# A test-time-training audio block: the gradient sweep over pairs of tiles, and queries from the stored transposed input

## The edit

The sweep steps over 48 pairs of tiles. A stage of a pair fills one PSUM bank with two halves of 256 columns, and ScalarE and VectorE work on both halves in one instruction. Keys and the first layer have a bank each, instead of 512 columns of a shared one. Silu's slope is built from Silu(z), Silu(-z) and Tanh(z/2), and several results are written back to PSUM. The two sums of the bias gradients move from VectorE to GpSimd. Queries are no longer computed in the sweep: the transposed, split input is stored in DRAM (250 KB a tile, where the queries took 125 KB), loaded in the block sweep as the stationary operand, and multiplied by [Wq W0new | Wq], 512 columns, so the block sweep's transposes and splits of the queries are gone. Wq W0new is computed once between the sweeps.

```diff
-POOL, STATS, AGGR, RSTD, NORM, X_T, LAYER0, LAYER1, BACK1, GRAD0 = -1, 1, 2, 2, 3, 4, 5, 6, 7, 8
+PAIRS = NJ // 2
+TAP, STAT, NORM, CUR, BACK = -3, -2, -1, 0, 1
+AHEAD = TAP
...
-    q_dram = nc.dram_tensor("q_dram", (B, TOKENS, D), F32, kind="Internal").ap()
+    xt_dram = nc.dram_tensor("xt_dram", (B, NJ, 128, 2 * KT * TOK), F32, kind="Internal").ap()
...
-            for t in range(NJ):
+            for t in range(AHEAD, PAIRS):
                 step(Step(0, t))
             with engine.Fori(1, B - 1) as b:
-                for t in range(NJ):
+                for t in range(PAIRS):
                     step(Step(b, t))
-            for t in range(NJ):
+            for t in range(PAIRS):
                 step(Step(B - 1, t))
-            for t in range(GRAD0):
-                step(Step(B, t))
+            step(Step(B, 0))
...
@@ gpsimd, each step @@
+                    if s.has(BACK):
+                        po.wait_ge(dz1_ready, s.n(BACK))
...
+                        po.tensor_tensor(dz_sum[:, 1], dz_sum[:, 1], dz1[:, :, :], ALU.add).then_inc(summed1, 1)
+                    if s.has(TAP):
+                        i = s.at(TAP)
+                        h = hbuf[:, 2 * i:2 * i + 2, :]
+                        po.wait_ge(pooled, s.n(TAP))
...
+                        po.tensor_tensor(h, pool[:, 4 * i:4 * i + 4:2, :], blur_w[:, 0], ALU.mult).then_inc(tok_ops, 1)
...
+                        po.tensor_tensor(h, h, tap2[:, :, :], ALU.add).then_inc(tok_ops, 1)
+                    if s.has(BACK):
+                        po.wait_ge(dz0_ready, s.n(BACK))
...
+                        po.tensor_tensor(dz_sum[:, 0], dz_sum[:, 0], dz0[:, :, :], ALU.add).then_inc(summed0, 1)
...
@@ scalar, each step @@
+                    if s.has(CUR):
+                        k = s.slot(CUR, 2)
+                        act.wait_ge(z0_filled, s.n(CUR))
...
+                        nc.scalar.activation(s0[:, :, :], pair(p_z0), ACT.Silu).then_inc(s0_ready, 1)
...
+                        nc.scalar.activation(n0[:, k], pair(p_z0), ACT.Silu, scale=-1.0)
+                        nc.scalar.activation(t0[:, k], pair(p_z0), ACT.Tanh, scale=0.5).then_inc(gates0_ready, 1)
+                    if s.has(BACK):
+                        act.wait_ge(dz1t_filled, s.n(BACK))
...
+                        nc.scalar.copy(dz1_t[:, :, HI], turned(p_z1)).then_inc(dz1th_ready, 1)
+                    if s.has(BACK):
+                        k = s.slot(BACK, 2)
+                        act.wait_ge(diff_ready, s.n(BACK))
...
+                        nc.scalar.activation(rdiff[:, 0, :], diff[:, 0, :], ACT.Identity, scale=rate[:, k, 0, :])
+                        nc.scalar.activation(rdiff[:, 1, :], diff[:, 1, :], ACT.Identity,
+                                             scale=rate[:, k, 1, :]).then_inc(rdiff_ready, 1)
+                    if s.has(CUR):
+                        k = s.slot(CUR, 2)
+                        act.wait_ge(u_ready, s.n(CUR))
+                        nc.scalar.activation(rate_t[:, :, :], p_v[0:TOK, :, D:D + 1], ACT.Tanh,
+                                             bias=half_bias[:, :], scale=0.5).then_inc(tanh_ready, 1)
+                        act.wait_ge(tanh_ready, s.n(CUR))
+                        nc.scalar.add(rate[:, k], rate_t[:, :, :], 1.0).then_inc(rate_ready, 1)
+                        act.wait_ge(x1t_filled, s.n(CUR))
...
+                        nc.scalar.copy(x1_t[:, :, HI], turned(p_z0)).then_inc(x1th_ready, 1)
                     if s.has(NORM):
+                        k, r, i = s.slot(NORM, 2), s.slot(NORM, 3), s.at(NORM)
                         act.wait_ge(shift_ready, s.n(NORM))
...
+                        nc.scalar.activation(xn[:, r, 0, :], hbuf[:, 2 * i, :], ACT.Identity, scale=rstd[:, k, 0:1],
+                                             bias=shift[:, k, 0:1])
+                        nc.scalar.activation(xn[:, r, 1, :], hbuf[:, 2 * i + 1, :], ACT.Identity,
+                                             scale=rstd[:, k, 1:2], bias=shift[:, k, 1:2]).then_inc(xn_ready, 1)
+                    if s.has(CUR):
+                        act.wait_ge(z1_filled, s.n(CUR))
...
+                        nc.scalar.activation(pair(p_dx), pair(p_z1), ACT.Silu).then_inc(s1_ready, 1)
+                    if s.has(NORM):
+                        act.wait_ge(xt_filled, s.n(NORM))
...
+                        nc.scalar.copy(x_t[:, s.slot(NORM, 2), :, HI], turned(p_k)).then_inc(xth_ready, 1)
+                    if s.has(CUR):
+                        k = s.slot(CUR, 2)
+                        nc.scalar.activation(p_v[0:TOK, :, 0:D], pair(p_z1), ACT.Silu, scale=-1.0).then_inc(n1_ready, 1)
+                        nc.scalar.activation(pair(p_z1), pair(p_z1), ACT.Tanh, scale=0.5).then_inc(t1_ready, 1)
+                        act.wait_ge(rate_ready, s.n(CUR))
+                        act.wait_ge(t1_ready, s.n(CUR))
+                        for a in range(2):
+                            m = p_z1[0:TOK, a * D:(a + 1) * D]
+                            last = nc.scalar.activation(m, m, ACT.Identity, scale=rate[:, k, a, :], bias=rate[:, k, a, :])
+                        last.then_inc(m1_ready, 1)
...
@@ vector, each step @@
+                    if s.has(TAP):
                         pool_rows(s)
+                    if s.t == AHEAD and isinstance(s.b, int) and s.b == 0:
+                        setup()
+                    if s.has(STAT):
+                        i = s.at(STAT)
+                        dve.wait_ge(tok_ops, s.n(STAT) * TOK_OPS)
+                        for a in range(2):
+                            nc.vector.bn_stats(stats[:, a, :], hbuf[:, 2 * i + a, :]).then_inc(stats_ready, 1)
+                    if s.has(CUR):
+                        dve.wait_ge(s0_ready, s.n(CUR))
+                        dve.wait_ge(k_filled, s.n(CUR))
...
+                        nc.vector.tensor_tensor(x1[:, s.slot(CUR, 2)], pair(p_k), s0[:, :, :],
+                                                ALU.add).then_inc(x1_ready, 1)
+                    if s.has(STAT):
+                        dve.wait_ge(stats_ready, 2 * s.n(STAT))
...
+                    if s.has(BACK):
+                        dve.wait_ge(dz1th_ready, s.n(BACK))
+                        low_turned(dz1_t, p_z1).then_inc(dz1t_ready, 1)
+                    if s.has(STAT):
+                        for a in range(2):
+                            last = nc.vector.bn_aggr(mv[:, a, :], stats[:, a, :])
+                        last.then_inc(mv_ready, 1)
+                    if s.has(CUR):
+                        dve.wait_ge(v_filled, s.n(CUR))
+                        dve.wait_ge(x1_ready, s.n(CUR))
+                        nc.vector.tensor_tensor(u[:, :, :], x1[:, s.slot(CUR, 2)], p_v[0:TOK, :, 0:D],
                                                 ALU.subtract).then_inc(u_ready, 1)
+                    if s.has(BACK):
+                        dve.wait_ge(dx_filled, s.n(BACK))
+                        dve.wait_ge(rdiff_ready, s.n(BACK))
+                        nc.vector.tensor_tensor(pair(p_dx), rdiff[:, :, :], pair(p_dx), ALU.add).then_inc(back_ready, 1)
+                    if s.has(CUR):
+                        dve.wait_ge(x1th_ready, s.n(CUR))
+                        low_turned(x1_t, p_z0).then_inc(x1t_ready, 1)
+                    if s.has(BACK):
+                        k = s.slot(BACK, 2)
+                        dve.wait_ge(back_ready, s.n(BACK))
+                        dve.wait_ge(gates0_ready, s.n(BACK))
+                        nc.vector.scalar_tensor_tensor(out=pair(p_dx), in0=n0[:, k], scalar=-1.0, in1=pair(p_dx),
+                                                       op0=ALU.add, op1=ALU.mult).then_inc(e0_ready, 1)
+                        dve.wait_ge(e0_ready, s.n(BACK))
...
+                        nc.vector.scalar_tensor_tensor(out=dz0[:, :, :], in0=t0[:, k], scalar=1.0, in1=pair(p_dx),
+                                                       op0=ALU.add, op1=ALU.mult).then_inc(dz0_ready, 1)
+                    if s.has(STAT):
+                        k = s.slot(STAT, 2)
+                        dve.wait_ge(rstd_ready, s.n(STAT))
...
+                        nc.vector.scalar_tensor_tensor(out=shift[:, k, :], in0=mv[:, :, 0], scalar=-1.0,
+                                                       in1=rstd[:, k, :], op0=ALU.mult,
+                                                       op1=ALU.mult).then_inc(shift_ready, 1)
+                    if s.has(CUR):
+                        dve.wait_ge(s1_ready, s.n(CUR))
...
+                        nc.vector.tensor_tensor(diff[:, :, :], u[:, :, :], pair(p_dx), ALU.add).then_inc(diff_ready, 1)
+                    if s.has(NORM):
+                        dve.wait_ge(xth_ready, s.n(NORM))
+                        low_turned(x_t[:, s.slot(NORM, 2)], p_k).then_inc(xt_ready, 1)
+                    if s.has(CUR):
+                        dve.wait_ge(n1_ready, s.n(CUR))
+                        dve.wait_ge(diff_ready, s.n(CUR))
```

(133 more changed lines are left out.)

628 lines of the change are left out of this document (196 added, 432 removed).

## The program it belongs to

```python
def _lmm(Ws, bs, x):
    for i in range(L):                       # L = 2
        x = x + jax.nn.silu(x @ Ws[i] + bs[i])
    return x
...
keys = x @ Wk
queries = x @ Wq
values = x @ Wv
alr = (jax.nn.sigmoid(x @ Wlr + blr) * MAX_ALR).reshape(-1)
...
gWs, gbs = jax.grad(loss_fn)((Ws, bs))       # loss: mean((_lmm(keys) - values)**2) * alr, summed over tokens
def adamw_step(p, g):
    return p * (1.0 - LR * WD) - LR * g / (jnp.sqrt(g * g) + EPS)
retrieved = _lmm(nWs, nbs, queries)
...
h = _L0_tok_ref(x, L0_tok_blur_kernel)       # max over 2 rows, blur of 3 taps, stride 2
h = h + _L0_attn_ref(_layernorm(h, axis=-1), ...)
h = h + _L0_ffn_ref(_layernorm(h, axis=-1), ...)   # 8 experts, 3 products each
return h
```

## Baseline

| | kernel before |
|---|---|
| time, median of 3 | 2880.26 us (2878.0 to 2880.73) |
| profiled execution, its own time | 2877.51 us |
| its span in the profile | 2875.7 us |
| TensorE (PE) busy | 2626.7 us, 91% |
| TensorE weight loads (PEld) | 2275.3 us, 79% |
| VectorE (DVE) busy | 1958.9 us, 68% |
| ScalarE (ACT) busy | 1591.8 us, 55% |
| GpSimd (POOL) busy | 699.3 us, 24% |
| same, from 300 to 900 us: PE, DVE, ACT, POOL | 494.9, 497.3, 227.0, 301.0 us of 600 |
| same, from 1400 to 2400 us: PE, DVE, ACT, POOL | 1000.0, 626.3, 663.3, 111.1 us of 1000 |
| mean granted TensorE clock, 300 to 900 and 1400 to 2400 us | 0.96 and 1.00 of full speed |

### One profiled run, no edit

One profiled execution on the slowest core, in us unless ns is written; L12 is line 12 of the kernel. 1 busy time (PEld: TensorE's weight loads), 2 busy tenths in 40 slices (PEclk: granted clock), 3 DMA queues, 4 the chain that ended last, 5 costly groups with the idle time before them and its releaser, 6 DMA issues.

```text
span 2875.7 us, 49135 instructions
## 1 busy us (share of the span) xinstructions
PE 2626.7 (91%) x15720; PEld 2275.3 (79%) x15720; DVE 1958.9 (68%) x4423; ACT 1591.8 (55%) x3141; POOL 699.3 (24%) x1082
## 2 busy tenths in 40 slices
PE   4888787787889569999999999999999999999998
PEld 3666666676667459898989889888989898989887
DVE  5988797787998766566666656665656565666654
ACT  2433343333444346666666666666666666666665
POOL 6545454544553231101101011010101111011000
PEclk8999999999999779999999999999999999999999
DMA  3111111111110221110001010101011110101000
GB/s 110 58 65 49 56 61 47 65 45 52 61 44 30 87 82 37 33 36 23 30 26 47 26 48 26 48 26 47 27 41 33 37 36 29 34 17 43 23 23 15
DMA packets 79575, 123.65 MB, mean 43 GB/s; under 512 B 3963, under 2 KB 72362, under 8 KB 77354
## 3 DMA queue, kind: packets, MB, share of 16 engines
q1 hardware_dynamic: 79354, 120.87, 12.9%
HBM read 59.42 MB, written 36.86 MB: 33 GB/s over the span
## 4 chain that ended last, share of the span: by engine, by line
PE 63%; POOL 1%; issue 1%; DVE 0%; DMA 0%; SPq 0%; ACT 0%; ACTq 0%; DVEq 0%; POOLq 0%
PE p L1459 55%; PE p_z L1459 5%; PE p_t L1465 2%; PE p_z L1515 1%; POOL ffn_w L1220 0%; DMA qin<-q_dram 0%; PE p_z L1529 0%; POOL rstd L1203 0%; POOL feat L1214 0%; POOL var_eps L1198 0%; SPq L1169 0%; PE p L1465 0%; DVE rs L1418 0%; DVE ffn_w L1442 0%; PE p_z L1525 0%
## 5 line engine op out<-in xcount | busy, mean ns | idle before, releaser
L1459 PE MATMUL p<-ffn_w,h2s 128*125 128x256 f32 x4608 | 603.2, 283 | 2.2 <-DVE h2s L1332 2.2
L1459 PEld LDWEIGHTS p<-ffn_w,h2s 128*125 128x125 f32 x4608 | 576.4, 186 | 19.4 <-DVE h2s L1332 3.0
L1459 PE MATMUL p<-h1s,ffn_w 128*128 128x500 f32 x2304 | 563.5, 393 | 1.0 <-DVE h1s L1332 1.0
L1459 PE MATMUL p<-xt_use,ffn_w 128*128 128x500 f32 x2304 | 561.2, 392 | 0.0
L1332 DVE TENSOR_TENSOR h2s<-h2f,h2s 128x500 fp32r<-128x500 f32 x384 | 262.5, 684 | 437.4 <-ACT h2s L1240 436.2
L1459 PEld LDWEIGHTS p<-xt_use,ffn_w 128*128 128x128 f32 x2304 | 426.6, 189 | 80.4
L1459 PEld LDWEIGHTS p<-h1s,ffn_w 128*128 128x128 f32 x2304 | 419.5, 188 | 76.4 <-DVE h1s L1332 1.2
L1235 ACT ACTIVATE h2f<-p,bn_shift,bn_scale 128x500 f32<-128x500 f32 x384 | 295.3, 769 | 319.0 <-PE p L1459 319.0
L1332 DVE TENSOR_TENSOR h1s<-h1f,h1s 128x500 fp32r<-128x500 f32 x384 | 261.0, 680 | 216.4 <-ACT h1s L1240 214.2
L1325 DVE SCALAR_TENSOR_TENSOR acc<-p,gate,acc 125x256 f32<-125x256 f32 x768 | 329.8, 475 | 37.2 <-PE p L1459 32.8
L1235 ACT ACTIVATE h1f<-p,bn_shift,bn_scale 128x500 f32<-128x500 f32 x384 | 295.3, 769 | 46.6 <-PE p L1459 46.6
(11 more groups left out here) (209 smaller groups left out, 3983.8 us busy)
## 6 DMA issues: line engine op xcount, KB each, us to landing
xt_use<-xt_new SPq DMA_DIRECT2D x24, 1000.0 KB, 10.4
h_dram<-hbuf SPq DMA_DIRECT2D x24, 500.0 KB
q_dram<-qbuf SPq DMA_DIRECT2D x96, 125.0 KB
qin<-q_dram SPq DMA_DIRECT2D x96, 125.0 KB
res<-h_dram SPq DMA_DIRECT2D x96, 125.0 KB
out_dram<-acc SPq DMA_DIRECT2D x24, 500.0 KB
rows<-in_x_dram SPq DMA_DIRECT2D x8, 1250.0 KB
rows<-in_x_dram SPq DMA_DIRECT2D x8, 1000.0 KB
```

Of the source, the lines that this page charges most:

```text
L1459: last = mm(dst, left(h, k), right(g, k), start=start and n == 1, stop=stop and n == 3 * KT, skip_group_check=True)
```

## On the chip

Change in run time: -8.4%.

The kernel after takes 2637.5 us (median; 2636.39 to 2638.85), against 2880.16 us before: a ratio of 0.9159, 95% interval 0.9143 to 0.9175, or 243 us less. The forecast was 2712 us with a range of 2660 to 2780, so the direction was right and the gain was 1.4 times as large as forecast (168 us).

A forecast was written before the change was run, and what follows sets the result against it. TensorE's queue was taken to bound the gradient sweep: 2880 us, less 196 us there, plus 28 us given back (23 in the block sweep, some 5 for the extra product and longer first steps), gives 2712 us, range 2660 to 2780.

The forecast's parts named there:

- TensorE's queue sets the pace: Gradient sweep before: TensorE's in-order queue bounds it, working about 8.3 us of a 9.16 us tile, longest wait 0.84 us.
- 0.2 us of waits: Gradient sweep after: an allowance of 0.4 us a pair on top of 15.3 us of TensorE work, giving 15.7 us.
- the split of the 512-column product: Gradient sweep: one product of 1.65 us becomes two of 256 columns, 0.98 us each, adding 0.31 us a tile.
- The border stalls: Gradient sweep: TensorE stands about 10 us per batch border for late rows, 7 x 10.2 us; earlier loads should remove this.
- The price in the block sweep: Block sweep: two transposes go (0.43 us), the first retrieval product grows (1.65 for 0.98); net +0.24 us, 96 times, 23 us.
- The rival, a slower kernel by single buffers for a pair: Gradient sweep: ScalarE and VectorE chain no longer hidden; 20 us a pair, kernel 2918 us; chance of slower 0.04.

## Afterwards

### Why the direction was right and the gain too small

**The main cause.** In the kernel before VectorE set the pace of the gradient sweep, at 8.9 us a tile; in the kernel after TensorE does, at 6.37 us a tile, and waits for nobody. Six runs show it, by their totals and by the step from one tile to the next, read away from the five jumps at which the sweep's hardware loop over the middle batches goes back to its head:

| kernel | time against its base | us a tile |
|---|---|---|
| before | | 8.9 |
| before, TensorE's query product taken away | 7 us less | 9.1 |
| before, the two bias-gradient sums moved from VectorE to GpSimd | 77 us less | 8.3 |
| before, both of these | 107 us less | 8.3 |
| before, GpSimd's pooling cut to 8 columns, so that it no longer stretches VectorE's operations | 97 us less | 7.9 |
| after | | 6.37 |
| after, the query product given back to TensorE | 60 us more | 6.9 |
| after, the two sums given back to VectorE | 1.5 us more, within the spread | 6.4 |

Before the change only what relieved VectorE made a tile shorter, and after it only what loaded TensorE made one longer. GpSimd is not the one: it stood 292 of 600 us waiting for VectorE, and with more work the kernel became faster. VectorE's work fell from 497 us of 600 (8.0 us a tile) to 403.5 of 560 (4.6 us a tile): one instruction for a pair costs 0.68 us where two of a tile cost 0.41 us each, the sums moved, the gates of silu are put together in fewer VectorE steps, and the operations that used to have both inputs in SBUF (all but the pooling of rows and one of two columns) now have one in PSUM and are no longer stretched. Of the 280 us that the sweep lost, the shorter tiles make about 225 us; the other 55 us are stalls at the jumps of the loop, told below.

**The step that failed: that TensorE's queue sets the pace, with 8.3 us of work in a tile of 9.16 us.** The prediction took the tile's period and subtracted only the longest wait shown, 0.84 us. What was left still held TensorE's other waits for VectorE, 0.17 and 0.23 us in the same tile. In the run with GpSimd's pooling cut to 8 columns, the same TensorE program ran a tile in 7.91 us with 0.44 us of wait shown: less than 7.5 us of work. Without the query product (0.81 us in that run, start to start) that is 6.66 us, and the kernel after needs 6.37 us. The prediction arrived at 7.65 us and then added 0.2 us of waits: 1.5 us a tile too much, about 140 us over 96 tiles. That the total missed by only 75 us is luck. The sum has no term for the start and the end of the sweep, which take 60 of the 672 us after, and it priced the block sweep 19 us too low. It met the 952 us of the sweep before only because a tile longer than most (9.16 us for 8.9) and seven stalls in the place of five stood in for the start and the end there.

A full VectorE stood in the same profile: 497 us busy of 600, no lower than TensorE's 495 us. Its operations of 0.41 us start 0.33 us apart, as in these two rows of the kernel before, and apart from the jumps hardly an idle time lies between them except one of 0.8 us a tile behind a copy of ScalarE:

```profile
433.38 0.41 DVE L716 SCALAR_TENSOR_TENSOR g<-p_kz,s 125x256 f32<-125x256 f32 x1
433.71 0.41 DVE L721 TENSOR_TENSOR x<-p_kz,s 125x256 f32<-125x256 f32 x1
```

A product that TensorE issues while VectorE is the one awaited costs nothing: with the sums moved, a tile took 8.26 us in the mean with the query product and 8.26 us without it.

**A term that was mis-sized: the split of the 512-column product, +0.31 us a tile.** The lengths of TensorE's rows overlap: six products of 256 columns are shown as 0.98 us but the next group starts 0.71 to 0.82 us later. Start to start, the 512-column product of the kernel before took 1.49 us, from 437.06 us to the row behind it:

```profile
438.55 0.28 PE L871 MATMUL p_kz<-bias,bias_on 128*125 128x256 f32 x1
```

Of the two of 256 columns that replace it the first layer's took 0.80 and 0.71 us in the two tiles of a pair (407.98 to 408.78, 408.90 to 409.61) and the keys' 0.72 us (a pair's twelve matmuls in 1.43 us): the split cost nothing.

**The border stalls: gone, as forecast, for another reason.** The prediction laid 10 us at each of 7 batch borders to late rows. With the sweep's loop written out and the loads unchanged, VectorE's stalls vanished and the sweep ended 55 us earlier. They belonged to the 5 jumps back to the loop's head, where VectorE stood 7.4 and 4.0 us with nothing to wait for; their price was 55 us, where the prediction had 71. The kernel after keeps the loop, with half as many steps in it, and its pairs follow each other every 12.7 us across the jumps; why its jumps cost nothing was not tried. Late row loads were not the cause, since the stalls went with the loads as they were. The Trainium skill, "Runtime: NRT & Kernel Launch", section "Instruction fetch mechanics", says that a taken branch to a target outside the instructions held must fetch them first; the stalls of the kernel before, at the jumps and only there, agree with it, though no run here measures the fetch itself, and the kernel after jumps back without a stall.

**The price in the block sweep: 42 us, not 23.** The growth of the product was read right (0.67 us forecast, 0.69 us measured), but the two transposes that went were credited with their shown length of 0.43 us, while start to start they held TensorE 0.14 us, and the group behind them 0.09 us more. TensorE is hardly ever idle in this stretch, so the difference of 0.46 us counts in full for each of 88 tiles.

**The rival, a slower kernel by single buffers for a pair, did not come about.** From 90 to 670 us the waits of TensorE's products for VectorE, in some 45 pairs, come to 3.1 us. The chain from layer 1 to its transposed gradient lies behind the products that stand in between.

What is left unmeasured is the pairing by itself: no run here pairs the tiles without the other changes. The difference between 6.66 and 6.37 us a tile is an estimate, from the two traces, of what it is worth on TensorE.

### What to carry to other kernels

Before an engine is said to set the pace, look at what its waits end on and at the engine named there: here two engines were equally busy (495 and 497 us of 600), and the one that the other waited for set the pace. The test is the step from one tile to the next: if work taken off an engine leaves the step as it was, that engine does not set the pace. Read the step apart from the jumps of a loop; a total mixes the two, and here 30 us that seemed to come from the query product lay at five jumps.

Work taken from an engine that does not set the pace pays nothing until the other is relieved far enough. The query product was worth nothing a tile at 8.9 us and at 8.3 us, and 0.56 us a tile once VectorE's work had fallen to 4.6 us, so here the change had to lighten both to come to 6.37 us. Price a group of TensorE's products by the distance to the start of the next group, in a stretch without waits, and not by the shown length.

### What the runs showed of the hardware

- A VectorE operation with two SBUF inputs of 256 columns took 0.41 us with GpSimd idle and 0.92 us while GpSimd's own operations (0.90 us each) ran; with GpSimd's operations cut to 8 columns it went back to 0.41 us. The operations of the kernel after with one input in PSUM took 0.68 us for 512 columns while GpSimd was busy 444 of 560 us. The Trainium skill, "SBUF — State Buffer", section "Who interferes with whom", states this: a VectorE instruction with two SBUF inputs contends with a GpSimd instruction that reads SBUF, and one with at most one SBUF input does not (outside modes that use both ports); the traces agree. It is not always VectorE that loses time: of GpSimd's own two sums of a pair in the kernel after, both of the same shape, one took 1.28 us and the other 2.17 us. The longer one runs beside VectorE's pooling of rows, which has both inputs in SBUF, started 0.17 us earlier (409.81 and 409.98 us) and took 1.22 us, as much as in the run with the sums on VectorE, where no GpSimd operation ran beside it.
- Jumps back in a loop cost VectorE about 11 us each in the kernel before, 2 to 3 us with the sums moved and the query product gone, and nothing visible in the kernel after. Writing the loop out saved 55 us in it and cost 30 us in another loop, where TensorE then stood 1.7 to 2.4 us in each of nine rounds with nothing to wait for.
- The mean granted TensorE clock from 300 to 900 us was 0.96 of 2.4 GHz in the kernel before. The loss lay at the jumps alone, where TensorE had stood some 10 us: 0.53 from 334 to 345 us, 1.00 from 345 to 440 us, and 1.00 throughout with the loop written out. It was 0.92 with the query product taken out, where TensorE waited up to 2 us in each tile and the clock fell to 1.2 GHz for 3.4 us about every third tile. In the kernel after, where TensorE has no gaps, it was 1.00.
